# Six banks for the transposed scores at the end of attention, tile-wise results of the last experts, expert weights loaded once

**Trace summary.** One profiled execution on the slowest core, in us unless ns is written; L12 is line 12 of the kernel. 1 busy time (PEld: TensorE's weight loads), 2 busy tenths in 40 slices (PEclk: granted clock), 3 DMA queues, 4 the chain that ended last, 5 costly groups with the idle time before them and its releaser, 6 DMA issues.

```text
span 437.8 us, 10337 instructions
## 1 busy us (share of the span) xinstructions
PE 329.2 (75%) x4342; PEld 241.3 (55%) x4342; DVE 226.4 (52%) x638; ACT 178.4 (41%) x369; POOL 122.0 (28%) x147
## 2 busy tenths in 40 slices
PE   0765798888867787689999960680697689999940
PEld 0433466666645584467868750320684467777840
DVE  5369877777711617994171114238717993231112
ACT  4461167666774453013263311656252013264300
POOL 7321100000040230066214463600200066224460
PEclk9898579999998957589999995596556589999995
DMA  8999500120039300011235416000000011244316
GB/s 208 173 204 202 117 5 5 32 58 9 5 107 312 89 0 0 2 32 43 68 100 166 125 59 201 0 0 0 0 1 1 1 38 38 76 150 145 116 36 195
DMA packets 36446, 34.17 MB, mean 78 GB/s; under 512 B 6208, under 2 KB 31344, under 8 KB 36240
## 3 DMA queue, kind: packets, MB, share of 16 engines
q1 hardware_dynamic: 34032, 29.10, 25.5%
q0 software_dynamic: 2368, 4.41, 3.1%
HBM read 21.62 MB, written 9.86 MB: 72 GB/s over the span
## 4 chain that ended last, share of the span: by engine, by line
PE 51%; DVE 28%; ACT 9%; DMA 4%; issue 3%; POOL 2%; SPq 2%; POOLq 0%; DVEq 0%
PE psum L1080 7%; PE psum L1060 6%; PE psum L925 5%; PE psum L1013 5%; DVE stacks L713 5%; DVE stacks L711 4%; PE psum L871 4%; PE psum L1004 4%; ACT split L442 3%; DVE negm L590 3%; PE psum L884 3%; PE psum L838 3%; ACT xn L401 3%; PE psum L852 2%; PE psum L827 2%
## 5 line engine op out<-in xcount | busy, mean ns | idle before, releaser
L442 ACT ACTIVATE split<-psum 128x384 f32<-128x384 f32 (+1 forms) x128 | 54.1, 474 | 35.6 <-PE psum L884 35.5
L590 DVE TENSOR_REDUCE negm<-psum 128x4 f32<-128x768 f32 (+1 forms) x64 | 56.4, 918 | 15.6 <-PE psum L884 15.5
L373 POOL DMA_INDIRECT ex_out<-yg,number x42 | 39.4, 939 | 63.3 <-DVE yg L767 54.1
L368 POOL DMA_INDIRECT ex_in<-xn,slot_i x32 | 33.7, 1053 | 75.8 <-DVE slot_i L730 67.3
L474 ACT ACTIVATE stacks<-psum,b 128x512 f32<-128x512 f32 x32 | 22.0, 687 | 69.4 <-PE psum L1004 69.4
L871 PE MATMUL psum<-band,eye 64*64 64x256 bf16 x448 | 36.2, 311 | 15.8 <-ACT split L442 8.6
L827 PE MATMUL psum<-ident,xn 128*128 128x128 f32 x64 | 17.2, 422 | 38.9 <-ACT xn L401 38.9
L884 PE MATMUL psum<-stacks 64*64 64x192 bf16 (+1 forms) x1024 | 45.1, 262 | 0.2 <-issue 0.2
L491 ACT ACTIVATE stacks<-psum,b 128x320 f32<-128x320 f32 x56 | 29.5, 527 | 34.2 <-PE psum L1060 33.8
L1080 PE MATMUL psum<-w,stacks 128*128 128x128 f32 (+1 forms) x336 | 42.6, 280 | 0.0
L401 ACT ACTIVATE xn<-x,ln_shift,ln_rstd 128x128 f32<-128x128 f32 x64 | 26.3, 483 | 39.7 <-DVE ln_shift L555 39.5
(11 more groups left out here) (146 smaller groups left out, 497.0 us busy)
## 6 DMA issues: line engine op xcount, KB each, us to landing
w<-in_W SPq DMA_DIRECT2D x32, 256.0 KB, 3.1
stacks<-split SPq DMA_DIRECT2D x24, 128.0 KB, 4.2
stacks<-split SPq DMA_DIRECT2D x12, 256.0 KB, 6.7
ex_in<-in_empty SPq DMA_DIRECT2D x2, 1128.8 KB, 9.4
stacks<-ex_out SPq DMA_DIRECT2D x8, 256.0 KB, 3.7
xg<-ex_in SPq DMA_DIRECT2D x28, 64.5 KB, 2.1
x<-in_x SPq DMA_DIRECT2D x4, 256.0 KB, 3.4
stacks<-in_zero_row SPq DMA_DIRECT2D x2, 512.0 KB, 7.8
```

The costliest lines, as they stand in the source:

```text
L368: nc.gpsimd.indirect_dma_start(ex_in[f], bass.IndirectOffsetOnAxis(ap=slot_i[:, t:t + 1], axis=0), xn[:, t, :], None).then_inc(S["scattere ...
L373: nc.gpsimd.indirect_dma_start(ex_out[f], bass.IndirectOffsetOnAxis(ap=number[0:m, e, j:j + 1], axis=0), yg[0:m, e % 2, j, :], None).then_ ...
L442: nc.scalar.activation(prT[:, b % RING, c, 2 * r:2 * (r + 1), cols], got[:, :, cols], ACT.Exp).then_inc(exp_ok, 1)
L590: V.tensor_reduce(negm[:, (b // 2) % 2, b % 2, :, 2 * c:2 * (c + 1)], psum[:, 2 * (u % 2):2 * (u % 2) + 2, 0:2 * KEYS].rearrange("p r (g k ...
```

**Old kernel.**

| | before |
|---|---|
| median of 3 runs | 442.7 us |
| the profiled execution, its own time | 439.57 us |
| its span | 437.8 us |
| TensorE (PE) busy | 329.2 us (75%) |
| VectorE (DVE) busy | 226.4 us (52%) |
| ScalarE (ACT) busy | 178.4 us (41%) |
| GpSimd (POOL) busy | 122.0 us (28%) |
| chain of waits, by engine | PE 51%, DVE 28%, ACT 9%, DMA 4% |
| scatters of results, L373 | 42, 939 ns each |
| weight loads | 32 of 256 KB, 3.1 us from issue to landing |
| moved by DMA, 22 to 44 us | 204 and 202 GB/s |

**Computes.**

```python
x = x + attn(layernorm(x))         # softmax over the window, 16 heads
x = x + ffn(layernorm(x))
x = x + ssm(layernorm(x))
x = x + ffn(layernorm(x))          # same weights as the first ffn

def ffn(tokens):                   # 2048 tokens, 8 experts, width 512
    final_e = route(tokens)        # top-1; at most 320 tokens an expert by probability, the rest go to expert 0
    for e in range(8):
        h = relu(tokens @ W1[e] + b1[e])
        y = h @ W2[e] + b2[e]
        out = out + where(final_e == e, y, 0)
```

**Modification.** Once the last `scores` unit is through, `scores_T` uses the six banks 0 to 5 in turn (from unit 51 on), and from pair 13 on `times_v` and what follows it alternates between the banks 6 and 7. The results of the experts 6 and 7 are signalled tile by tile, with their middle tile in bank 0 or 1; the bias and the scatter go by tiles for all experts. All the weights have a place of their own and are loaded once, one 256 KB load after each pair's maxima rows in the attention part, and the loads of constants are spread over more pairs. The zero fill of the second layer's buffers is issued once the first layer's logits are there.

```diff
@@ -59,6 +59,33 @@
 DB = 64
 PR = DB + 32
 A_EPS = 1e-4
+WIDE = 102
+SIX = 13
+def bank_T(n):
+    return 4 + n % 3 if n < WIDE else (n - WIDE) % 6
+def before_T(n):
+    return max((m for m in range(n) if bank_T(m) == bank_T(n)), default=None)
+def bank_V(i):
+    return 6 if i >= SIX and i % 2 else 7
+def before_V(i):
+    return max((j for j in range(i) if bank_V(j) == bank_V(i)), default=None)
+def bank_Y(e, j):
+    return e % 2 if e >= E - 2 and j == 1 else 6 + e % 2
 def window(b):
@@ -136,7 +163,7 @@
         prow = ranking[:, 0:TOK]
         before = ranking[:, TOK:2 * TOK].bitcast(BF16).rearrange("p (b t) -> p b t", b=4)
-        w1, w2 = sb("w1", [D, 2, FF]), sb("w2", [P, 2, FC * D])
+        w1, w2 = sb("w1", [D, E, FF]), sb("w2", [P, E, FC * D])
         hT = hidden[:, 0:2 * TOK].rearrange("p (b c t) -> p b c t", b=2, c=FC)
         y_sb = hidden[:, 2 * TOK:].rearrange("p (t d) -> p t d", d=D)
         onT = y_sb.rearrange("p (c t) d -> p c (t d)", c=NCH)
@@ -168,7 +195,7 @@
             "logits", "lg", "exp_in", "exp", "prob", "prow_t", "prow", "prow_v", "before", "count", "slot", "scattered", "g_in0", "g_in1", "g_in2",
             "h0", "r0", "y0", "ysb0", "x0", "gt", "gT", "number", "h", "r", "y", "yg", "yg_out0", "yg_out1", "x")}
             for f in range(2)]
-        w1_in, w2_in = ([sem(f"{n}_loaded{b}") for b in range(2)] for n in ("w1", "w2"))
+        w_in = [sem("expert0_loaded"), sem("experts_loaded")]
         returned = [sem(f"experts_returned{c}") for c in range(NCH)]
         bias_done, proj, delta_ok, b_ok, c_ok, abs_ok, e_ok, ln_ok, sp_ok, abar_ok, ch_ok, ssm_y, x3_ok, abs2 = (sem(n) for n in (
             "ssm_bias", "ssm_proj", "delta", "ssm_b", "ssm_c", "abs", "exp_abs", "log1p", "softplus", "a_bar", "ch", "ssm_y", "x3", "aneg"))
@@ -233,56 +260,44 @@
                                  (wout, a["ssm_Wout"]), (bv, col(a["b_v"])), (a_log, a["ssm_A_log"]), (bin_raw, a["ssm_b_in"]))[first:last]:
                     sp.dma_start(dst[:], src).then_inc(consts, 16)
+            def weights1(e):
+                sp.dma_start(w1[:, e, :], a["W1"][e]).then_inc(w_in[min(e, 1)], 16)
+            def weights2(e):
+                sp.dma_start(w2[:, e, :].rearrange("p (c d) -> p c d", c=FC), a["W2"][e].rearrange("(c p) d -> p c d", p=P)).then_inc(w_in[min(e, 1)], 16)
             for i in range(NT):
                 maxima_rows(i)
-                if 6 <= i < 12:
-                    constants(3 * (i - 6), 3 * (i - 5))
-            for f in range(2):
+                if 3 <= i < 14:
+                    constants(2 * (i - 3), 2 * (i - 2))
+                if i % 2 == 1:
+                    weights1(i // 2)
+                else:
+                    weights2(i // 2)
+            def zeros(f):
                 sp.dma_start(ex_in[f][0:SLOTS, :], a["empty"]).then_inc(zeroed[f], 16)
                 sp.dma_start(ex_out[f][0:TOK, :], a["zeros"]).then_inc(zeroed[f], 16)
+            zeros(0)
+            sp.wait_ge(f_sems[0]["lg"], 1)
+            zeros(1)
             def experts(f):
                 S = f_sems[f]
-                def weights1(e):
-                    if e == 2:
-                        sp.wait_ge(S["h0"], FC * NCH)
-                    elif e > 2:
-                        sp.wait_ge(S["h"], FC * (e - 2))
-                    sp.dma_start(w1[:, e % 2, :], a["W1"][e]).then_inc(w1_in[e % 2], 16)
-                def weights2(e):
-                    if e == 2:
-                        sp.wait_ge(S["y0"], NCH)
-                    elif e > 2:
-                        sp.wait_ge(S["y"], e - 2)
-                    sp.dma_start(w2[:, e % 2, :].rearrange("p (c d) -> p c d", c=FC), a["W2"][e].rearrange("(c p) d -> p c d", p=P)).then_inc(w2_in[e % 2], 16)
                 def tokens(e):
                     b = e % 3
                     for j, (at, m) in enumerate(CAPT):
                         sp.dma_start(xg[0:m, b, j, :], ex_in[f][CAP * (e - 1) + at:CAP * (e - 1) + at + m, :]).then_inc(S[f"g_in{b}"], 16)
-                if f == 1:
-                    sp.wait_ge(f_sems[0]["y"], E - 1)
-                for e in range(2):
-                    weights1(e)
-                    weights2(e)
                 sp.wait_ge(S["scattered"], 16 * NT)
                 for e in range(1, 4):
                     tokens(e)
-                weights1(2)
-                weights2(2)
-                for e in range(1, E - 2):
-                    weights1(e + 2)
-                    if e + 3 < E:
-                        sp.wait_ge(S["gt"], e)
-                        sp.wait_ge(S["number"], e)
-                        tokens(e + 3)
-                    weights2(e + 2)
+                for e in range(4, E):
+                    sp.wait_ge(S["gt"], e - 3)
+                    sp.wait_ge(S["number"], e - 3)
+                    tokens(e)
                 sp.wait_ge(S["x0"], 1)
                 sp.wait_ge(S["yg_out0"], 16 * len(CAPT) * ((E - 1) // 2))
@@ -368,8 +383,8 @@
                     nc.gpsimd.indirect_dma_start(ex_in[f], bass.IndirectOffsetOnAxis(ap=slot_i[:, t:t + 1], axis=0), xn[:, t, :], None).then_inc(S["scattered"], 16)
                 for e in range(1, E):
-                    pool.wait_ge(S["yg"], e)
                     for j, (at, m) in enumerate(CAPT):
+                        pool.wait_ge(S["yg"], len(CAPT) * (e - 1) + j + 1)
                         nc.gpsimd.indirect_dma_start(ex_out[f], bass.IndirectOffsetOnAxis(ap=number[0:m, e, j:j + 1], axis=0), yg[0:m, e % 2, j, :], None).then_inc(S[f"yg_out{e % 2}"], 16)
             norm(1)
@@ -438,7 +453,7 @@
                     if c == 0 and b >= RING:
                         act.wait_ge(pv_done, (b - RING + 1) // 2 + 1)
                     for r in range(HALF):
-                        got = bank[4 + (2 * u + r) % 3][:, 0:2 * KEYS].rearrange("p (g k) -> p g k", g=2)
+                        got = bank[bank_T(2 * u + r)][:, 0:2 * KEYS].rearrange("p (g k) -> p g k", g=2)
                         nc.scalar.activation(prT[:, b % RING, c, 2 * r:2 * (r + 1), cols], got[:, :, cols], ACT.Exp).then_inc(exp_ok, 1)
             def out_T(i):
@@ -446,7 +461,7 @@
                 act.wait_ge(pv_done, i + 1)
                 if i > 0:
                     act.wait_ge(o_back, i)
-                nc.scalar.copy(oT[:].rearrange("p g q -> p (g q)"), bank[7][:, 0:2 * P]).then_inc(oT_ok, 1)
+                nc.scalar.copy(oT[:].rearrange("p g q -> p (g q)"), bank[bank_V(i)][:, 0:2 * P]).then_inc(oT_ok, 1)
             act.wait_ge(v_ok, NCH)
             act.wait_ge(v_ok2, NCH)
@@ -601,7 +616,9 @@
             def out_norm(i):
                 dve.wait_ge(o_back, i + 1)
-                back = bank[7][:, 2 * P:].rearrange("p (n w) -> p n w", w=32)[:, :, 0:PAIR].rearrange("p n (m w) -> p n m w", m=2)
+                if i > 0:
+                    dve.wait_ge(on_ok, i)
+                back = bank[bank_V(i)][:, 2 * P:].rearrange("p (n w) -> p n w", w=32)[:, :, 0:PAIR].rearrange("p n (m w) -> p n m w", m=2)
                 V.reciprocal(rden[:], back[:, :, :, DH]).then_inc(rden_ok, 1)
                 dve.wait_ge(rden_ok, i + 1)
                 V.tensor_tensor(on[:, i, :].rearrange("p (n m d) -> p n m d", m=2, d=DH), back[:, :, :, 0:DH],
@@ -760,12 +777,11 @@
                     b = e % 2
                     if e + 1 < E:
                         numbers(e + 1)
-                    dve.wait_ge(S["y"], e)
                     if e >= 3:
                         dve.wait_ge(S[f"yg_out{b}"], 16 * len(CAPT) * ((e - 1) // 2))
                     for j, (at, m) in enumerate(CAPT):
-                        ins = V.tensor_tensor(yg[0:m, b, j, :], bank[6 + b][0:m, D * j:D * (j + 1)], b2[0:m, D * e:D * (e + 1)], ALU.add)
-                    ins.then_inc(S["yg"], 1)
+                        dve.wait_ge(S["y"], len(CAPT) * (e - 1) + j + 1)
+                        V.tensor_tensor(yg[0:m, b, j, :], bank[bank_Y(e, j)][0:m, D * j:D * (j + 1)], b2[0:m, D * e:D * (e + 1)], ALU.add).then_inc(S["yg"], 1)
                 dve.wait_ge(S["x0"], 1)
                 for c in range(NCH):
                     xc = x[:, TPC * c:TPC * (c + 1), :]
@@ -903,9 +919,12 @@
                 if c == 0 and (b == 0 or b % 2 == 1 and b + 1 < NBLK):
                     i = (b + 1) // 2
                     pe.wait_ge(max_in[i % 4], 64 * (i // 4 + 1))
-                if u >= 1:
-                    pe.wait_ge(exp_ok, 2 * u - 1)
-                out = [bank[4 + (2 * u + r) % 3] for r in range(HALF)]
+                for n in (2 * u, 2 * u + 1):
+                    if before_T(n) is not None:
+                        pe.wait_ge(exp_ok, before_T(n) + 1)
+                    elif n >= WIDE and n % 2 == 0:
+                        pe.wait_ge(neg_ok, 2 * NBLK - 1 + (n - WIDE) // 2)
+                out = [bank[bank_T(2 * u + r)] for r in range(HALF)]
                 banded(out, b)
                 products(out, b, c, ks, qs).then_inc(sT_done, 1)
@@ -913,8 +932,10 @@
```

(29 more changed lines are left out.)

**Effect.** The edit saved 1.3% of the run time.

| | before | after |
|---|---|---|
| median | 442.34 us (441.87 to 442.99, 4 runs) | 437.31 us (433.28 to 443.19, 4 runs) |
| ratio of the runs | | 0.9872, interval 0.9829 to 0.9915 |
| profiled execution, its time and span | 439.57, 437.8 us | 436.59, 434.8 us |
| TensorE busy | 329.2 us | 327.4 us |
| read from HBM | 21.62 MB | 17.43 MB |

The run of 443.19 us fell into the chip's disturbed state and is not in the ratio. The kernel is faster by 1.3%, about 5 us, and its times lie further apart than before.

The account below looks back on a forecast made before the run. Three limits: TensorE and ScalarE handing over three banks, GpSimd's last scatters, and TensorE already busy in the experts. Terms -2.6 - 0.7 - 3.6 - 0.3 + 0.8 = -6.4 us gave 436.3 us, range 433.3 to 439.8.

Parts of the forecast that it names:

- The scatters at the ends of the expert layers: End of each expert layer: by tiles, GpSimd's scatters start without the 1.72 us idle; saves 1.8 us a layer, 3.6 both.
- The six score banks and the second value bank: End of attention: pair of blocks 4.3 us instead of 5.1, saving 2.6 us; 0.74 us wait before last product gone.
- The half-clock product, left as it was: End of attention: the long product of 2.74 us is half-clock work and was left as it is, no saving counted.
- The weights loaded once: Experts: half of the weight traffic goes, but TensorE is busy all the time there already; 0.3 us saved at most.
- The loads in the queue of the maxima rows: Start of attention: 256 KB of weights ahead of the second pair's rows, 1.3 us more, 0.8 us of it exposed.

**Why the sum came out near, with one term lost.**

The main cause of the measured gain, 442.3 to 437.3 us, is the results of the experts handed on by tiles. With that part alone in the kernel before, it took 437.8 us beside 441.8, a ratio of 0.989, and the whole change has 0.987. The other two parts alone measured nothing clear: 0.9995 (0.9949 to 1.004) for the banks, 0.999 (0.995 to 1.003) for the weights loaded once.

- **The scatters at the ends of the expert layers, forecast 3.6 us.** The trace has 1.74 us in each layer: from the last expert product to the last scatter 3.41 us instead of 5.15. The mechanism is the forecast one. GpSimd was idle for 1.72 us until all of expert 6 was there, and now starts its scatter 0.31 us behind the one before. The term was short of what this part brings, though: 0.9 us more lies between the layers, and that goes with the clock. The half-clock period of TensorE that follows the first layer lasts 23.9 us in the kernel before and 20.5 us in the one after, and one that starts near 337 us 17.1 and 13.7 us; in all the kernels traced the stretch between the first layer's last scatter and the second's last product is 156.7 to 156.8 us with the short periods and 157.2 to 158.2 us with the long ones. Three of the four kernels with the tiles have the short ones, and none of the others. That a shorter idle time of TensorE (13.65 us instead of 15.42 ahead of the next layer norm) brings it about is argued, not shown.
- **The six score banks and the second value bank, forecast 3.3 us: this step failed.** The mechanism works, and more than forecast: a pair of blocks takes 3.9 to 4.1 us instead of 5.1 to 5.2, for a forecast of 4.3 (TensorE's own work in a pair, put at 4.1 us, is 3.69 us of busy time in the kernel before). But the profiled end of attention, from the twelfth product of values on, got 1.5 us longer, 24.4 us for 22.8. TensorE, now faster, stood 5.69 us ahead of its last but one product of values, for no semaphore: it had run out of code. It is fed in blocks of 16 KB, some 4 to 5 us apart at this pace, and the block due near 130 us came at 136.1 us, since 2 MB of zeros for the expert buffers had been issued at 127.6 us. With the fill behind attention the block came at 130.3 us, the pause was gone, the stretch took 17.6 us, and the kernel 431.6 us (ratio to the kernel before 0.98, interval 0.9732 to 0.9867). With the fill moved 31 us earlier the pause went there, 3.78 us at 103.6 us. With the banks alone in the kernel before it was 4.54 us. The forecast took both engines' own work for the limit and did not ask what else TensorE needs to go faster. The kernel before has the late block too (136.4 us, 8.9 us after the one before), but its TensorE had started 5,160 of its 8,684 loads and products then, and not yet the 5,209 at which the faster ones stood still; it stood there for only 0.17 us.
- **The half-clock product, left as it was.** In the kernel before one product of values took 2.74 us. It did not stay: the pause brought its own, 6.8 us at half clock from 136.9 us on, and without the pause all of the stretch had the full clock. So by the traces the step from 22.8 to 17.6 us holds the product's 1.2 us too, and the forecast of 3.3 us stands against some 4 us. That these are the banks' alone is not shown. The kernel before with its fills put behind attention took 437.9 us beside 442.1 (ratio 0.9891), though its trace, one of the longer of its four executions, needed 23.8 us for the end of attention, with 6.8 us of half clock in it. Multiplied with the 0.9889 of the tiles this gives 0.978, and the whole change with its fill behind attention has 0.98: in the whole times the six banks show no gain beyond the tiles and the later fill, and what they are worth with the code in time stays open.
- **The weights loaded once, forecast 0.3 us.** TensorE was busy for 10 of 10 us in the experts already, and the stretch from the end of attention to the last product is 114.3 us before and after. The term is nothing within what was measured there. With this part alone the kernel took 440.4 us beside 441.8, and attention ended 1.6 us sooner; why was not shown.
- **The loads in the queue of the maxima rows, forecast 0.8 us lost.** The forecast wait at the second pair is there, 0.52 us instead of 0.24 for the rows' DMA. From the first transposed scores to the first product of values it takes 10.27 us instead of 10.00, and from there to the twelfth 60.9 instead of 60.3. But with the loads alone, where that wait is 0.48 us, the two stretches take 9.96 and 59.7 us, so no cost of the loads shows.

The forecast of 436.3 us was close to 437.3 by luck: a lost term of 3.3 us stood against a tile term that brought 1 us more than its 3.6 and a cost of 0.8 us that did not show. With these and without the 0.3 us for the weights the forecast 6.4 us become 4.6, beside 5.0 measured. The two profiled executions differ by only 3.0 us (spans of 437.8 and 434.8 us), since in them the banks lost 1.5 us; the one of the kernel before was 2.8 us shorter than its median.

**What to carry to other kernels.**

When a change makes TensorE's instruction rate higher (small matmuls back to back, here some 60 instructions a microsecond), look in the DMA view at when its code blocks come, and keep large transfers that nobody waits for out of that stretch: here issuing one 2 MB fill behind attention took the changed kernel from 437.3 to 431.6 us (medians of two sets of runs), and with the fill in its old place six banks brought nothing. An idle group released by "issue" for several microseconds, with its inputs ready, is the sign. And a queue of indirect DMAs at the end of a layer is paced by its own 1.26 us each: feed it as early as its first tile is there.

**What the hardware showed beside that.**

- A fill that moves at 300 GB/s held TensorE's next block up until its own last packets ended. In the kernel after these are sixteen packets of 64 KB, 2.6 us each on the mean, that end between 134.6 and 136.5 us; the block came at 136.1. With the banks alone the fills of both layers were in the queues until 146.6 us, and the block came at 136.9 all the same, so it does not wait until the queues are empty. The Trainium skill's "DMA: Bandwidth & Descriptors", section "Queues, rings and completion order", has each engine take turns between the queues by packets. The arrival during the second fill agrees with it. But by that rule alone a block would wait for one packet of the fill, and the arrival in the kernel after, 9.8 us after the block before instead of 4.4 with the late fill, shows a longer wait. No run here shows in which step of the fetch it arises.
- In the traces with a pause of TensorE of 3.8 to 5.7 us a period of half clock goes with it: 6.8 us in the kernel after, 3.4 us with the banks alone, 3.4 us with the early fill. In the kernel after, the two products behind the pause took 2.0 us more than at full clock. The four traces with three banks have 3.4 us of half clock from 130.7 to 132.4 us on with no pause ahead of it, and no trace with six banks has that one.
- With the banks alone TensorE has a pause of the same kind with no fill near: 0.80 us at 85.4 us, inside a product of values, after a block that came at 83.7 us, 5.0 us after the one before.
- The runs spread more than within 0.3%: the kernel before took 437.8 to 444.7 us over 25 runs, so a single time says little here below 1%, and a trace's stages say more.
